# Graph layers on one core: the diagonal branch's bias moved from TensorE to VectorE, ScalarE and VectorE work reordered, a third PSUM bank in pass two

### What does this kernel compute?

```python
# layer 1 (attention, no output projection)
q, k, v = x @ Wq + bq, x @ Wk + bk, x @ Wv + bv
scores = q k^T / sqrt(32) + beta * adj, masked where adj is 0
out = softmax(scores) @ v

# layer 2, twice, with its own weights each time
u = einsum('bid,bjd->bij', h, h) / sqrt(384)
a = softmax(u)
delta = a * adjacency
attn = delta / (sum(delta) + 1e-10)
hl = h @ wl.T + b_l
hs = h @ ws.T + b_s
hr = h @ wr.T + b_r
ctx = (attn * upper) @ hl + diag(attn)[..., None] * hs + (attn * lower) @ hr
h = relu(layernorm(ctx) * g + beta)
```

### What was edited?

In the convolution passes the matmul with the bias is gone, with the constants it needed. The bias is broadcast into a tile `own`; VectorE adds it while it takes SELF out of PSUM (`itself`), and the scaling by the diagonal moves into the instruction that adds the context. ScalarE no longer copies SELF, so its counter counts two copies for each unit and SELF waits for VectorE's counter instead. ScalarE's two scalings go behind the RIGHT copy. VectorE does its norm work ahead of the context and the sum of the exponentials behind it; in the first convolution pass the norm of unit n-2 is done where that of n-1 was. The first transposition of the attention is moved from ahead of the first unit to behind its SELF product. In the attention pass without an output projection the projections ahead use three banks.

```diff
+        THIRD = (0, 1, 2, 0, 1, 2, 0, 1, 2, 0, 1, 2, 1)
+
         def bank_of(par, pos):
-            return ps_p[(par + pos) % 2]
+            return ps_p[(par + pos) % 2] if wo else (*ps_p, ps_y)[THIRD[pos]]
...
-                if counted(3 * (n - 1) + m + 1):
-                    pe.wait_ge(act_h, 3 * (n - 1) + m + 1)
+                if m == SELF:
+                    if counted(n):
+                        pe.wait_ge(dve_s, n)
+                elif counted(2 * (n - 1) + m + 1):
+                    pe.wait_ge(act_h, 2 * (n - 1) + m + 1)
                 for c, (l, r) in enumerate(SPLIT):
                     for t in range(KT):
                         last = nc.tensor.matmul(ps_h[m][:, :D], hT[gpar][:, l, t, s * P:(s + 1) * P], W[m][:, r, t, :],
-                                                start=c + t == 0, stop=m != SELF and c == 2 and t == KT - 1)
-                if m == SELF:
-                    last = nc.tensor.matmul(ps_h[m][:, :D], pick[:, :], bias[:, :], start=False, stop=True)
+                                                start=c + t == 0, stop=c == 2 and t == KT - 1)
                 last.then_inc(pe_h, 1)
...
-            pe.wait_ge(c_zero, zeros)
-            attention_T(0)
-            pe.wait_ge(c_row, rows_ready)
...
                     project(n, i, par, s, SELF)
                     if s == 0:
                         rows_T(i + 1, 1 - par, (2,))
+                    if isinstance(n, int) and n == 0:
+                        attention_T(0)
...
-            for step in range(1, 3):
-                attention(0, 0, step)
+            attention(0, 0, 1)
...
-                    standardise(n - 2, b)
-                    normed(n - 4, pair * 4 + 2 * par + s // 2 - 2, b)
                     left_right(n, b, RIGHT)
                     if s == 0:
                         rows_T(i + 1, 1 - par, (1,))
+                    standardise(n - 2, b)
+                    normed(n - 4, pair * 4 + 2 * par + s // 2 - 2, b)
                     relu(n - 2, pair * 4 + 2 * par + s // 2 - 1, b)
-                    act.wait_ge(pe_h, 3 * n + 3)
-                    act.wait_ge(dve_dg, i + 1)
-                    if counted(n - 1):
-                        act.wait_ge(dve_c, n - 1)
-                    nc.scalar.activation(hs[b][:, :], ps_h[SELF][:, :D], ACT.Copy, scale=diag[par][:, s:s + 1]).then_inc(act_h, 1)
+                    if isinstance(n, int) and n == 0:
+                        attention(0, 0, 2)
...
-            def context(n, b):
+            def itself(n, b):
 
                 if not inside(n, units):
                     return
+                dve.wait_ge(pe_h, 3 * n + 3)
+                nc.vector.tensor_tensor(hs[b][:, :], ps_h[SELF][:, :D], own[:, :], ALU.add).then_inc(dve_s, 1)
+
+            def context(n, g, gpar, s):
...
-                nc.vector.tensor_tensor(c0[b][:, :], ps_c[:, :D], hs[b][:, :], ALU.add).then_inc(dve_c, 1)
+                nc.vector.scalar_tensor_tensor(out=c0[b][:, :], in0=hs[b][:, :], scalar=diag[gpar][:, s:s + 1],
+                                               in1=ps_c[:, :D], op0=ALU.mult, op1=ALU.add).then_inc(dve_c, 1)
...
                     n, b = i * UNITS + s, s % 2
-                    context(n - 1, 1 - b)
-                    if s == 2:
-                        attention(i + 1, 1 - par, 1)
+                    itself(n - 1, 1 - b)
                     if s == 3:
                         attention(i + 1, 1 - par, 3)
                     if ends:
                         inner_norm(n - 3, pair * 4 + 2 * par + (s - 3) // 2, 1 - b)
                     else:
-                        inner_norm(n - 1, pair * 4 + 2 * par + (s + 1) // 2 - 1, 1 - b)
+                        inner_norm(n - 2, pair * 4 + 2 * par + s // 2 - 1, b)
+                    if s:
+                        context(n - 1, i, par, s - 1)
+                    else:
+                        context(n - 1, i - 1, 1 - par, UNITS - 1)
                     if s == 1:
                         attention(i + 1, 1 - par, 0)
                     if s == 2:
+                        attention(i + 1, 1 - par, 1)
                         attention(i + 1, 1 - par, 2)
```

More of the change, by code:

```diff
@@ L70, in __init__ @@
         self.ident = sb("ident", [P, P])
-        self.pick = sb("pick", [P, P], F32R)
         self.mhalf = sb("mhalf", [P, 1])
@@ L83, in __init__ @@
         c_zero = nc.alloc_semaphore("c_zero")
-        c_pick = nc.alloc_semaphore("c_pick")
         c_heads = nc.alloc_semaphore("c_heads")
@@ L108, in _ @@
             def _(dve):
[L109 to L113, removed]
                 for b in range(2):
@@ L232, in exists @@
             return inside(i + (2 if AHEAD[pos][0] == "x" else 1), groups)
+        THIRD = (0, 1, 2, 0, 1, 2, 0, 1, 2, 0, 1, 2, 1)
         def bank_of(par, pos):
-            return ps_p[(par + pos) % 2]
+            return ps_p[(par + pos) % 2] if wo else (*ps_p, ps_y)[THIRD[pos]]
         def user_before(i, pos):
+            bank = THIRD[pos]
             while True:
-                pos -= 2
+                pos -= 2 if wo else 1
                 if pos < 0:
                     i, pos = i - 1, pos + len(AHEAD)
+                if not wo and THIRD[pos] != bank:
+                    continue
                 if exists(i, pos) or isinstance(i, int) and i < -1:
@@ L820, in digcn_pass @@
         W = [a.sb(f"w{m}", [P, 2, KT, D], F32R) for m in range(3)]
-        ident, ones, pick, raw, s_raw = shared.ident, shared.ones, shared.pick, shared.raw, shared.s_raw
+        ident, ones, raw, s_raw = shared.ident, shared.ones, shared.raw, shared.s_raw
         mhalf, minus, epst, epsi = shared.mhalf, shared.minus, shared.epst, shared.epsi
         loaded = [16 * n for n in shared.loads]
-        brow = a.sb("brow", [P, D])
-        bround = a.sb("bround", [P, D], F32R)
-        bias = a.sb("bias", [P, D], F32R)
+        own = a.sb("own", [P, D])
         sides = a.sb("sides", [P, GPU, D])
@@ L870, in digcn_pass @@
         s_out = [a.sem(f"s_out{b}") for b in range(2)]
-        s_small, s_xa, c_zero, c_row, c_mask = (a.sem(x) for x in ("s_small", "s_xa", "c_zero", "c_row", "c_mask"))
+        s_small, s_xa, c_mask = (a.sem(x) for x in ("s_small", "s_xa", "c_mask"))
         pe_w, act_w, dve_w = a.sem("pe_w"), a.sem("act_w"), a.sem("dve_w")
@@ L875, in digcn_pass @@
             a.sem(x) for x in ("act_x", "act_f", "act_h", "act_e", "act_a", "act_z", "act_y"))
-        dve_u, dve_mx, dve_sum, dve_dsum, dve_deps, dve_rs, dve_attn, dve_wide, dve_pk, dve_dg = (
-            a.sem(x) for x in ("dve_u", "dve_mx", "dve_sum", "dve_dsum", "dve_deps",
+        dve_s, dve_u, dve_mx, dve_sum, dve_dsum, dve_deps, dve_rs, dve_attn, dve_wide, dve_pk, dve_dg = (
+            a.sem(x) for x in ("dve_s", "dve_u", "dve_mx", "dve_sum", "dve_dsum", "dve_deps",
                                "dve_rs", "dve_attn", "dve_wide", "dve_pk", "dve_dg"))
@@ L882, in digcn_pass @@
             a.sem(x) for x in ("pool_x", "pool_h", "pool_d", "pool_pick", "pool_ve", "pool_rs", "pool_ve2", "pool_rs2"))
-        n_small = 2 + 4 + 2
+        n_small = 1 + 4 + 2
         steps = 3 * KT
-        zeros = 1
         masks = 7
-        rows_ready = 2
         items = {LEFT: 0, RIGHT: 1, SELF: 2}
@@ L896, in _ @@
             sp.dma_start(edge[0][:, :, :], adj_g[0]).then_inc(s_edge[0], 16)
-            for row in (0, 32):
-                sp.dma_start(brow[row:row + 1, :], row_biases[SELF]).then_inc(s_small, 16)
+            sp.dma_start(own[:, :], row_biases[SELF].to_broadcast([P, D])).then_inc(s_small, 16)
             for g in range(GPU):
@@ L1006, in side_biases @@
             def side_biases(n, b):
-                pool.wait_ge(act_h, 3 * n + 2)
+                pool.wait_ge(act_h, 2 * n + 2)
                 pool.wait_ge(s_small, 16 * n_small)
@@ L1158, in _ @@
                 nc.scalar.activation(W[m][:, 0, t, :], ps_w[step % 4][:, :D], ACT.Copy).then_inc(act_w, 1)
[L1159 to L1162, removed]
             def rows_T(g, gpar, tiles=range(KT)):
@@ L1259, in _ @@
         def _(dve):
-            nc.vector.memset(bias[:, :].bitcast(F32), 0.0).then_inc(c_zero, 1)
             for step in range(steps):
@@ L1265, in _ @@
                                         ALU.subtract).then_inc(dve_w, 1)
-            dve.wait_ge(act_w, steps + 1)
             dve.wait_ge(s_small, 16 * n_small)
-            nc.vector.tensor_tensor(bias[32:33, :], brow[32:33, :], bround[32:33, :].bitcast(F32),
-                                    ALU.subtract).then_inc(c_row, 1)
             dve.wait_ge(c_mask, masks)
@@ L1311, in attention @@
                     nc.vector.tensor_tensor(diag[gpar][:, :], st[:, 2, :], st[:, 5, :], ALU.mult).then_inc(dve_dg, 1)
-            def context(n, b):
+            def itself(n, b):
                 if not inside(n, units):
                     return
+                dve.wait_ge(pe_h, 3 * n + 3)
+                nc.vector.tensor_tensor(hs[b][:, :], ps_h[SELF][:, :D], own[:, :], ALU.add).then_inc(dve_s, 1)
```

(18 more changed lines are left out.)

### What does the profiler show before the change?

How to read it: one execution, slowest core, us unless ns; L and a number is a source line. 1 busy time by engine, 2 the same in 40 slices (tenths; PEclk the granted TensorE clock), 3 DMA queues, 4 the chain that set the end, 5 groups by cost and what they waited for, 6 DMA issues and landing times. The chain is left out here.

```text
span 2796.7 us, 66048 instructions
## 1 busy us (share of the span) xinstructions
PE 2603.2 (93%) x22686; PEld 2220.3 (79%) x22686; DVE 2019.2 (72%) x3473; ACT 1563.3 (56%) x3192; POOL 1807.4 (65%) x2045
## 2 busy tenths in 40 slices
PE   7999999987999999869999979999997899999997
PEld 6888888875777777668888868777775788888886
DVE  4888888874888888746666655677776488888887
ACT  4555555544565555545656646666665555555553
POOL 2777777772666666646666646777776377777776
PEclk9999999998999999979999989999998999999999
DMA  3222222112222222132122122222222212222211
GB/s 107 71 71 69 68 68 68 57 47 84 73 79 84 75 74 76 51 97 73 58 65 68 57 76 85 92 81 80 91 80 66 66 59 67 68 71 68 68 57 49
DMA packets 179196, 200.52 MB, mean 72 GB/s; under 512 B 56580, under 2 KB 179080, under 8 KB 179080
## 3 DMA queue, kind: packets, MB, share of 16 engines
q1 hardware_dynamic: 179080, 198.99, 22.9%
HBM read 136.03 MB, written 62.91 MB: 71 GB/s over the span
## 5 line engine op out<-in xcount | busy, mean ns | idle before, releaser
L1099 PE MATMUL l_ps_h<-l_w,l_hT 128*128 128x384 f32 x3456 | 680.5, 344 | 22.6 <-ACT l_hlr L1193 22.0
L418 PE MATMUL l_ps_p<-l_xT,l_w 128*128 128x512 f32 x2592 | 678.1, 406 | 16.8 <-ACT l_qT L559 8.7
L1099 PEld LDWEIGHTS l_ps_h<-l_w,l_hT 128*128 128x128 f32 x3456 | 595.8, 189 | 75.0 <-issue 40.7
L418 PEld LDWEIGHTS l_ps_p<-l_xT,l_w 128*128 128x128 f32 x2592 | 468.2, 189 | 123.7 <-ACT l_qT L559 16.1
L345 POOL TENSOR_TENSOR l_pr<-l_sc,l_st 128x768 f32<-128x768 f32 x192 | 283.4, 1476 | 389.9 <-DVE l_st L693 389.9
L315 POOL TENSOR_TENSOR v<-v,l_bvs 128x768 f32<-128x768 f32 x192 | 376.0, 1958 | 0.0
L412 PE MATMUL l_ps_p<-l_w,l_xT 128*128 128x384 f32 x1728 | 341.9, 344 | 21.2 <-ACT l_k L565 17.7
L578 ACT ACTIVATE v<-l_ps_p 64x192 f32<-64x192 f32 x768 | 250.1, 326 | 175.2 <-PE l_ps_p L412 168.0
L1010 POOL TENSOR_TENSOR l_hlr<-l_hlr,l_sides 128x768 f32<-128x768 f32 x128 | 239.6, 1872 | 167.0 <-ACT l_hlr L1193 167.0
L700 DVE TENSOR_REDUCE l_st<-l_pr 128x12 f32<-128x768 f32 x192 | 182.8, 952 | 202.5 <-ACT l_pr L611 200.4
L412 PEld LDWEIGHTS l_ps_p<-l_w,l_xT 128*128 128x128 f32 x1728 | 294.7, 188 | 29.6 <-ACT l_k L565 21.2
(11 more groups left out here) (127 smaller groups left out, 4369.4 us busy)
## 6 DMA issues: line engine op xcount, KB each, us to landing
rows<-l_yo SPq DMA_DIRECT2D x256, 192.0 KB, 1.9
l_xa<-rows SPq DMA_DIRECT2D x64, 768.0 KB, 5.0
l_xr<-rows SPq DMA_DIRECT2D x192, 192.0 KB, 2.4
l_xa<-in_x SPq DMA_DIRECT2D x16, 768.0 KB, 5.0
l_xr<-in_x SPq DMA_DIRECT2D x64, 192.0 KB, 2.4
out<-l_yo SPq DMA_DIRECT2D x64, 192.0 KB, 1.9
l_edge<-in_adj SPq DMA_DIRECT2D x80, 128.0 KB, 2.4
raw<-in_L_gnn_Wq SPq DMA_DIRECT2D x3, 576.0 KB, 6.1
```

What stands on the lines that cost most here:

```text
L418: last = nc.tensor.matmul(bank[:, :], W[m][:, l, t, o * P:(o + 1) * P], rows[:, r, t, :], start=c + t == 0, stop=c == 2 and t == KT - 1)
L1099: last = nc.tensor.matmul(ps_h[m][:, :D], hT[gpar][:, l, t, s * P:(s + 1) * P], W[m][:, r, t, :], start=c + t == 0, stop=m != SELF and c = ...
```

### How fast was the old version?

| | |
|---|---|
| median of the timed runs | 2798.38 us |
| the profiled execution | 2798.66 us, span 2796.7 us |
| TensorE busy | 2603.2 us (93%) |
| VectorE busy | 2019.2 us (72%) |
| GpSimd busy | 1807.4 us (65%) |
| ScalarE busy | 1563.3 us (56%) |
| mean granted TensorE clock | 0.976 of full speed |
| 16 DMA engines, busy share of queue 1 | 22.9% |

### What was expected?

TensorE, busy 93% of the span, was taken to bound the kernel. Four savings summing to 73 us and 6 us of new waits gave 2798 - 73 + 6 = 2731 us, with 2714 to 2755 us in 8 of 10 cases.

### Faster or slower?

Faster: a run takes 3.0% less time than it did.

The kernel after took 2714.09 us (median of four runs, 2712.71 to 2715.62) against 2798.12 us before: a ratio of 0.9701, 95% interval 0.9684 to 0.9718, or 84.0 us less. The profiled execution has a span of 2712.9 us.

What follows compares the result with a forecast made beforehand.

Steps and rivals of the forecast that it cites:

- The bias matmul: Both convolution passes: the next product starts 0.18 us after each bias matmul, so dropping 128 of them saves 23 us.
- The wait for the RIGHT copy: Almost all in the second convolution pass: products wait 22.0 us for ScalarE's copy; putting it first saves 20 us.
- The first transposition: Two passes: its 9.2 us wait for VectorE is filled by the first unit, which awaits GpSimd's low parts; saves 6 us.
- The third bank in pass two: Waits for k and q copies, 17.7 and 8.7 us: a copy gets one projection more of time, saving 24 us.
- New waits for VectorE: Convolution passes: SELF now waits for VectorE, which gains 71 us of work, most fitting idle time; 6 us of new waits.
- the way in which the time could end slower: VectorE paces both convolution passes, costing 0.65 us a unit, 83 us in 128 units, ending at 2808 us; slower 0.02.

### Why the total held and its terms did not

**The main cause.** Half of the 84.0 us gained comes from one swap in ScalarE's stream. In the second convolution pass (pass four) two scalings that wait for GpSimd's row statistics stood ahead of the copy of the RIGHT product, and TensorE could not refill that bank until the copy was made. In the kernel before, with nothing changed but the scalings put behind the copy, the pass fell from 504.9 to 461.9 us, by 43.0 us; in the kernel after, with them put back ahead, it rose by 43.3 us. The other parts: the third PSUM bank 23 us (pass two 560.4 to 537.0 us; 560.1 us with it taken back alone), the shorter first turn 9.4 us and 9.5 us in the two convolution passes (first turn: from a pass's first matmul to the second unit's products), and the bias matmul 11.2 us in pass three. Against that, giving SELF and its bias to VectorE made pass four longer than it need be: behind its first turn it takes 445.7 us, where the kernel before with the scalings alone moved takes 433.7 us. Pass three: -9.4 - 11.2 = -20.6 us, as measured. Pass four: -43.0 for the scalings, -9.3 for the first turn (28.2 to 18.9 us), +12.1 for the rest, -40.2 us in all.

The prediction was 2731 us, in a range of 2714 to 2755; the time, 2714.09 us, came out on the range's lower edge. The mechanisms that it named were all there; one that it did not name, ScalarE's wait for a pass's small loads, is likely to have added some 5 us. Of its five terms two had their size, the third bank and the bias matmul, and the second of these only if what VectorE takes back in pass four is counted under VectorE, as it is here.

- *The bias matmul, 0.18 us from start to start in 128 units, 23 us.* Right for pass three: 11.2 us, and a tenth matmul put back in the kernel after cost 10.8 us. In pass four the same matmul put back cost 1.1 us, because TensorE no longer sets the pace there: the 11 us that it frees are lost again in the last term below.
- *The wait for the RIGHT copy, 22.0 us on the list, counted as 20.* This is the step that was most mis-sized: it was worth 43. Besides the 22.0 us a further 5.3 us were listed for GpSimd's add to the same rows, and they went with it. And the list of idle time counts only what lies beyond the last matmul's own duration. Moving the scalings alone took 29.3 us of idle time and 13.5 us of "busy" time out of TensorE in that pass, at the same number of matmuls. A second reading would have told it beforehand: both convolution passes do the same TensorE work, and behind their first turns they took 425.7 and 476.5 us, 50.7 us apart, of which only 6.4 us is a longer wait for the next pass at the end.
- *The first transposition, 9.2 us of waits, counted as 6 after GpSimd's low parts.* It was 18.9 us for both passes. GpSimd's part cost only 0.87 us a pass. With the transposition alone put back the two passes grew by 6.5 and 6.7 us: the wait itself was 4.56 us, and behind it, at a granted clock of 0.50, the first nine products took 3.23 instead of 1.82 us. Some 2.8 us a pass are left. The trace of before shows ScalarE waiting 2.50 us there for the pass's small loads, which the change no longer needs so early; that this is the cause was argued from the traces and not run alone.
- *The third bank in pass two, 24 us.* Right: 23.5 us, and 23.1 us when taken back, where pass two differs by up to 5 us from one execution to the next. A new wait came with it, 13.6 us for the load of the rows that TensorE now reaches earlier.
- *New waits for VectorE, 6 us.* Mis-sized. The forecast named the danger, as the way in which the time could end slower, for both passes and by 0.65 us a unit. It came true in pass four alone and by less: 445.7 us against the 421.6 us at which TensorE can go (reached when one VectorE add of 0.62 us was left out of each unit), 24.1 us or 0.38 us a unit. The listed wait for VectorE's copy is 14.8 us, again less than its cost. In pass three VectorE was busy 266.9 of 414.5 us, and TensorE waits nowhere for it.

So three errors met. The scalings were worth 23 us more than counted and the first turn 13 us more, and VectorE's cost in pass four was 18 us more. Together, 23 + 13 - 18 = 18, close to the 17 us between 2731 and 2714. That the time still lies inside the range, by 0.09 us, is luck: without the error of 18 us on VectorE the other two, together 36 us, would have put it near 2695 us.

The new order of VectorE's stream was never run alone. In pass three a first turn shorter by 9.4 us and a tenth matmul worth 10.8 us leave 0.4 us of the 20.6 us for it; in pass four whatever it costs or saves is inside the 24.1 us.

### What carries over to other kernels?

Price a wait of a pipelined TensorE by comparing the stage with one that does the same matmuls, or by the distance of starts, and not by its idle rows: here 27.3 us of listed waits in a pass (22.0 for ScalarE's copy, 5.3 for GpSimd's add) were worth 43 us. In the stream of an engine that empties PSUM banks for TensorE, look first for an instruction that waits for a third engine ahead of a copy, and put it behind: here two of them cost 43 us. Before work is moved to a second engine, add up that engine's load for each stage by itself: 64 instructions of 0.55 us were free in the pass where VectorE was busy 64% of the time, and made it the pace where it came to 85%. A share below 100% is not yet room: between its instructions VectorE also stood still, for 68.7 us of the 445.7 us in that pass.

### What did the runs show of the hardware?

The length of a VectorE instruction depends on what GpSimd does at that moment. In pass four of the kernel after, an instruction on four elements a partition took 1260 ns on average; with one VectorE add per unit left out, which shifts the two streams against each other, the same instruction took 162 ns. Groups of VectorE in pass four, kernel after:

```profile
L1325 DVE TENSOR_TENSOR l_c<-l_c,l_gain 128x384 f32<-128x384 f32 x64 | 54.4, 851 | 0.0
L1332 DVE SCALAR_TENSOR_TENSOR l_c<-l_c,l_xr 128x384 f32<-128x384 f32 x64 | 53.6, 837 | 11.0 <-DVE l_c L1327 6.6 <-ACT l_yo L1207 2.7
L1272 DVE SCALAR_TENSOR_TENSOR l_st<-l_st 128x4 f32<-128x4 f32 x15 | 18.9, 1260 | 0.5
```

The same groups with one add per unit left out:

```profile
L1325 DVE TENSOR_TENSOR l_c<-l_c,l_gain 128x384 f32<-128x384 f32 x64 | 46.3, 723 | 0.0
L1330 DVE SCALAR_TENSOR_TENSOR l_c<-l_c,l_xr 128x384 f32<-128x384 f32 x64 | 35.8, 560 | 11.4 <-DVE l_c L1325 6.6 <-ACT l_yo L1207 3.1
L1272 DVE SCALAR_TENSOR_TENSOR l_st<-l_st 128x4 f32<-128x4 f32 x15 | 2.4, 162 | 0.5
```

And the timeline of the kernel after round one of them:

```profile
1839.91 1.85 POOL L1003 TENSOR_TENSOR l_hlr<-l_hlr,l_sides 128x768 f32<-128x768 f32 x1
...
1840.45 1.34 DVE L1272 SCALAR_TENSOR_TENSOR l_st<-l_st 128x4 f32<-128x4 f32 x1
...
1841.82 0.18 DVE L1275 RECIPROCAL l_st<-l_st 128x4 f32<-128x4 f32 x1
```

VectorE's small instruction starts at 1840.45 and ends at 1841.79, when GpSimd's add over 768 elements, running since 1839.91, has ended at 1841.76. The Trainium skill's page "SBUF — State Buffer", in "SBUF: two separate sides", says that a VectorE instruction with two SBUF inputs and a GpSimd instruction that reads SBUF contend for one port pair under an exclusive lock, so that the later one waits for the whole of the other. The trace agrees, with 1260 against 162 ns, and also in what did not change: VectorE's statistics, which read one tensor from SBUF, took 561 and 562 ns in both kernels, and its add of the context, whose second tensor is in PSUM, 615 and 614 ns. In pass four VectorE's busy time fell by 80.8 us (377.0 to 296.2) when instructions of together 39.4 us were left out; the other 41 us were time in which its instructions were lengthened, nearly all of it in the three groups above (8.1, 17.8 and 16.5 us). So in this pass the load of VectorE was no fixed sum: some 41 of its 377 us were waiting for the neighbour.
